# Sorted dynamics: first-layer weight fetches of both chunks ahead of the waits for rows, and the refinement scale folded into its weights

**Trace summary.** The page is one execution under the profiler, slowest core; times in us unless marked ns, Lnnn a source line. Parts: engine busy times, 40 slices in busy tenths (PEclk is TensorE's granted clock), DMA queues, the critical chain, the costliest instruction groups (busy, mean ns, idle before and its releaser), DMA issues. The chain is left out here.

```text
span 1647.3 us, 20401 instructions
## 1 busy us (share of the span) xinstructions
PE 1228.2 (75%) x5706; PEld 838.7 (51%) x5709; DVE 958.0 (58%) x1882; ACT 620.5 (38%) x1395; POOL 417.9 (25%) x374
## 2 busy tenths in 40 slices
PE   3549999989999989634798052506997989799782
PEld 2437777667777668622465051303554545455431
DVE  3677888758888644223544346501575756757571
ACT  1343333323333323212232021204575756767570
POOL 1432222102222013434200645261013021221303
PEclk9779999989999989757799575656698988999896
DMA  3001011001111052035000202243001011110100
GB/s 91 0 8 32 31 33 32 21 13 33 33 33 33 12 153 48 1 115 163 1 21 25 63 5 53 57 143 101 26 1 53 25 39 39 39 39 1 52 1 1
DMA packets 93369, 68.83 MB, mean 42 GB/s; under 512 B 13612, under 2 KB 88173, under 8 KB 93180
## 3 DMA queue, kind: packets, MB, share of 16 engines
q1 hardware_dynamic: 88444, 57.32, 12.1%
q0 software_dynamic: 4864, 10.76, 1.9%
HBM read 34.80 MB, written 20.93 MB: 34 GB/s over the span
## 5 line engine op out<-in xcount | busy, mean ns | idle before, releaser
L695 POOL TENSOR_TENSOR grad_h_hl<-grad_h,grad_h_hl 128x512 fp32r<-128x512 f32 x64 | 83.1, 1298 | 349.0 <-ACT grad_h_hl L674 349.0
L2275 PE MATMUL bank<-dyn_w,expert_hidden 128*128 x320 | 132.4, 496 | 0.0
L2396 DVE TENSOR_SCALAR softplus<-ctrl_b 128x1152 f32<-128x1152 f32 (+1 forms) x40 | 33.4, 836 | 119.5 <-ACT ctrl_b L2361 119.4
L682 ACT CAST grad_r_hl<-bank 128x128 fp32r<-128x128 f32 x64 | 17.0, 265 | 220.8 <-PE bank L645 220.8
L637 PEld LDWEIGHTS bank<-grad_hT,theta_proj 128*128 128x128 f32 x512 | 68.4, 195 | 6.1 <-ACT grad_hT L677 0.8
L637 PE MATMUL bank<-grad_hT,theta_proj 128*128 128x128 f32 x512 | 69.0, 279 | 0.0
L704 DVE SCALAR_TENSOR_TENSOR grad_s<-grad_sig,bank 128x512 f32<-128x512 f32 x64 | 44.0, 688 | 37.6 <-ACT grad_sig L668 37.6
L618 PE MATMUL bank<-grad_dval,grad_k 128*128 128x512 f32 x128 | 65.5, 593 | 0.0
L620 PE MATMUL bank<-grad_dgate,grad_k 128*128 128x512 f32 x128 | 65.4, 592 | 0.0
L2241 PE MATMUL bank<-kindT,dyn_b 12*128 12x128 bf16 x160 | 39.2, 245 | 34.4 <-issue 31.0
L2361 ACT COPY ctrl_b<-bank 128x128 f32<-128x128 f32 x240 | 64.6, 269 | 0.0
(11 more groups left out here) (483 smaller groups left out, 3512.9 us busy)
## 6 DMA issues: line engine op xcount, KB each, us to landing
tile_w<-expert_w_rows SPq DMA_DIRECT2D x80, 128.0 KB, 2.7
grad_kT<-kT SPq DMA_DIRECT2D x66, 128.0 KB, 2.0
token_rows_sorted<-zeros SPq DMA_DIRECT2D x1, 5440.0 KB
grad_k<-ktok SPq DMA_DIRECT2D x64, 64.0 KB, 1.8
w_natural<-L_ffn_w SPq DMA_DIRECT2D x16, 256.0 KB, 6.0
token_rows<-token_rows_sorted SPq DMA_DIRECT2D x10, 288.0 KB, 5.4
token_rows<-token_rows_sorted SPq DMA_DIRECT2D x10, 256.0 KB, 2.9
sorted_in<-zeros SPq DMA_DIRECT2D x1, 2496.0 KB
```

The lines of the kernel that those rows point to most:

```text
L695: nc.gpsimd.tensor_tensor(hp[a][:, 1, :], h[a][:, :], hp[a][:, 0, :], ALU.subtract).then_inc(m["h_low"], 1)
L2275: last = nc.tensor.matmul(cb[:, c0:CTRL], hp[u][:, s, cols], g.w2flat[:, at], start=False, stop=True)
```

**Starting point.**

| what | value |
|---|---|
| median of 3 runs | 1646.23 us |
| profiled execution, its span | 1649.15 us, 1647.3 us |
| PE, DVE, ACT, POOL busy | 1228.2, 958.0, 620.5, 417.9 us |
| PE's idle time ahead of L2241 that no recorded instruction ends, 1127 to 1600 us | 31.0 us in 4 waits |
| POOL 128x512 additions and products of the output, L2148, L2150, L2154 (x10 each) | 1379, 1266, 1305 ns |
| POOL subtraction of the mean, L1803, 128x512 | 1040 to 1171 ns |
| DVE reads of a 128x512 bank, L2400 | 689 ns |
| DVE's routing chain, first reduction to last cast | 1051.51 to 1074.90 us |
| fetch of a tile's first-layer weights, issue to landing | 2.7 us (median) |
| last state ready; last output store issued | 1613.75; 1641.11 us |

**Computes.**

```python
integrated, v = xf, 0
for _ in range(2):
    ctx = concat([integrated, v])
    shared_ctrl = gelu(ctx @ shared_w1 + shared_b1) @ shared_w2 + shared_b2
    ctrl = experts(ctx, top-2 indices, w1, b1, w2, b2)     # per token
    x_next, v_next = ...                                   # integrator on both controls, weighted
    halt = sigmoid(gelu(integrated @ halt_w1 + halt_b1) @ halt_w2 + halt_b2)
    integrated, v = integrated + halt * (x_next - integrated), v + halt * (v_next - v)
refined = gelu(integrated @ refine_w1 + refine_b1) @ refine_w2 + refine_b2
out = x + xf + integration_weight * refined                # x: residual
```

**Change tried.** SyncE now issues the weight fetches of both chunks of a round before it waits for anything of the refinement. The integration weight is multiplied into the refinement's second-layer weights and bias, and the scaled bias is added to the rows of the staging tile, all on GpSimd at the end of the routing stage. VectorE adds the refinement's product, straight from its bank, to the rows; ScalarE's copy and GpSimd's three operations are gone. VectorE's copies of the state no longer wait for the output. After the last round the refinement of chunk 0 stands ahead of the transposes of the last state.

```diff
@@ route_phase, gpsimd
                 pool.wait_ge(cut, 3)
+                pool.wait_ge(dyn_loaded, 16 * len(loads))
+                c.link(nc.gpsimd.tensor_tensor(g.rb2[:, :], g.rb2[:, :], g.iw[:, :], ALU.mult))
+                c.link(nc.gpsimd.tensor_tensor(g.rw2[:, :, :], g.rw2[:, :, :], g.iw[:, :].unsqueeze(1).to_broadcast([P, 2, P]),
+                                               ALU.mult))
+                pool.wait_ge(xr_ready, CHUNKS)
+                xs = g.stage[:, :, P + META:ROW]
+                c.link(nc.gpsimd.tensor_tensor(xs, xs, g.rb2[:, :].unsqueeze(1).to_broadcast([P, TILES, P]), ALU.add))
@@ dynamics_phase, order of the uses of bank Z
-    use(z_use, "state", LAST, 3)
     for u in range(2):
+        if u == 1:
+            use(z_use, "state", LAST, 3)
         for j in range(2):
             use(h_use, "refine", LAST, u, j)
         use(z_use, "refined", LAST, u)
@@ sync
-                for c in range(2 * ROUNDS):
-                    if c >= 2:
-                        sp.wait_ge(m["hid_done"], h_use[c // 2 - 1, 2 + c % 2, 1] + 1)
-                        weights(c)
-                        sp.wait_ge(m["out_ready"], c - 1)
-                    sp.dma_start(tiles(xr[c % 2][:, :]), sorted_rows(c, slice(P + META, ROW))).then_inc(xr_loaded[c % 2], 16)
+                for u in range(2):
+                    rows_to_add_to(0, u)
+                for i in range(1, ROUNDS):
+                    for u in range(2):
+                        sp.wait_ge(m["hid_done"], h_use[i - 1, 2 + u, 1] + 1)
+                        weights(i * 2 + u)
+                    for u in range(2):
+                        sp.wait_ge(m["z_read"], z_use["refined", i - 1, u] + 1)
+                        rows_to_add_to(i, u)
@@ gpsimd, output(i, u)
                     pool.wait_ge(m["z_read"], z_use["refined", i, u] + 1)
-                    ro = tiles(xT[u][:, :])
-                    nc.gpsimd.tensor_tensor(ro, ro, spread_row(g.rb2), ALU.add).then_inc(m["ro_order"], 1)
-                    pool.wait_ge(m["ro_order"], c * 2 + 1)
-                    nc.gpsimd.tensor_tensor(ro, ro, spread_row(g.iw), ALU.mult).then_inc(m["ro_order"], 1)
-                    pool.wait_ge(m["ro_order"], c * 2 + 2)
-                    pool.wait_ge(xr_loaded[u], 16 * (i + 1))
-                    wait(pool, stored[u], i * 16 * CT)
-                    nc.gpsimd.tensor_tensor(tiles(xx[u][:, :]), tiles(xr[u][:, :]), ro, ALU.add).then_inc(m["out_ready"], 1)
-                    pool.wait_ge(m["out_ready"], c + 1)
@@ tensor, end of the phase
-                state_of(LAST, 3)
                 for u in range(2):
+                    if u == 1:
+                        state_of(LAST, 3)
                     pe.wait_ge(m["z_read"], z_use["state", LAST, 2 + u] + 1)
@@ scalar
-                def refined(i, u):
-                    read_z(z_use["refined", i, u], xT[u][:, :])
...
-                            if (t, s) == (1, 0) and refined_in(i, n):
-                                refined(i - 1, n)
@@ vector
                 def state_of(i, n):
-                    if n < 2 and i > 0:
-                        dve.wait_ge(m["out_ready"], (i - 1) * 2 + n + 1)
                     read_z(z_use["state", i, n], xT[n % 2][:, :])
+
+                def refined(i, u):
+                    wait(dve, stored[u], i * 16 * CT)
+                    dve.wait_ge(xr_loaded[u], 16 * (i + 1))
+                    dve.wait_ge(m["z_done"], z_use["refined", i, u] + 1)
+                    nc.vector.tensor_tensor(xx[u][:, :], xr[u][:, :], Z[:, :], ALU.add).then_inc(m["z_read"], 1)
...
                             integrate(*behind(i, n))
                         if prepared_in(i, n) is not None:
                             meta(prepared_in(i, n))
+                        if refined_in(i, n):
+                            refined(i - 1, n)
                         clamp(o, u, slice(0, EARLY), SETS - 3)
...
                 integrate(LAST, 3)
+                refined(LAST, 0)
                 state_of(LAST, 3)
+                refined(LAST, 1)
```

More of the change, by code:

```diff
@@ L2016, in dynamics_phase @@
         "scattered", "z_done", "z_read", "hid_done", "hid_ready", "ctrl_done", "ctrl_read", "min_ready", "table_ready",
-        "exp_ready", "ln_ready", "xm_ready", "vel_ready", "state_ready", "meta_ready", "order", "ro_order", "out_ready")}
+        "exp_ready", "ln_ready", "xm_ready", "vel_ready", "state_ready", "meta_ready", "order")}
     sorted_loaded = [k.sem(f"sorted_loaded{c}") for c in range(2 * ROUNDS)]
@@ L2121, in weights, with rows_to_add_to @@
                                          ).then_inc(w1_loaded[c % 2], 16)
-                for c in range(2):
-                    weights(c)
+                def rows_to_add_to(i, u):
+                    sp.dma_start(tiles(xr[u][:, :]), sorted_rows(i * 2 + u, slice(P + META, ROW))).then_inc(xr_loaded[u], 16)
+                for u in range(2):
+                    weights(u)
                 sp.wait_ge(m["scattered"], 16 * TILES)
@@ L2378, in _ @@
                         refine_gelu(LAST, u, j)
-                    refined(LAST, u)
             @block.vector
```

**After the run.** Change in run time: -3.7%.

The changed kernel takes 1590.94 us, the median of 4 runs (1586.84 to 1595.0); the kernel before, run beside it, 1647.34 us (1645.22 to 1654.64). The ratio is 0.9633, with a 95% interval of 0.9594 to 0.9672: 56 us less. The profiled execution took 1592.87 us, its span is 1591.1 us, against 1647.3 us before.

What follows compares the result with a forecast made beforehand. TensorE was taken to run the dynamics almost without a gap, except for 7.99 us idle at step 1 of rounds 1 to 4. Sum: 1646 - 42 (step 1) - 11 (tail) + 7 (routing, additions) = 1600 us; 8 in 10 between 1584 and 1614.

Steps and rivals of the forecast that it cites:

- step 1 of rounds 1 to 4: Dynamics: with chunk 1's weight fetches issued earlier, step 1 falls from 31.80 to about 21 us, 42 us less in four.
- The tail: Last state to last store: chunk 0's refinement beside the last integration, one VectorE addition for chunk 1; about 11 us less.
- The routing stage: End of routing: GpSimd's 128x4096 addition takes 8 to 11 us beside VectorE's chain; 6 us taken as cost.
- VectorE's ten additions from the bank: Refinements: VectorE's additions of the product fall into its idle time, about 1 us in all.
- The rival: Dynamics: bank stays taken through an integration, TensorE waits, routing loses 11 us; about 1650 us; no chance of its own given.

**Why the prediction was right, and where it missed.**

The forecast was 1600 us, 46 us less; measured were 1590.94 us, 56 us less, inside the range of 1584 to 1614. The main cause is that TensorE no longer stands still for first-layer weights, since SyncE issues their fetches ahead of a row fetch that has to wait: that step, the second of the four of a round (step 1, counted from 0), got 44.4 us shorter in sum, of 56.2 us between the two traced spans. The mechanism was forecast. In the two traces the 10 us beyond the forecast come from TensorE's clock in other stages, which no term of the sum has, and of it 7.7 us, in the routing stage, are chance. (A round takes two chunks of 512 rows, 0 and 1, through four steps; the tail is the time from the last state to the last store.)

**The main cause, step 1 of rounds 1 to 4: right.** The forecast was that TensorE stands still there because SyncE issues chunk 1's weight fetches behind a row fetch that waits for GpSimd's output, that the start of the step would then be bounded by ScalarE's softplus and gelus, and that each step 1 would fall from 31.8 to about 21 us, 42 us in four (the two figures give 10.8 a round, 43 in four). In the traces TensorE's waits for these weights (31.0 us in 4) are gone, step 1 is 20.2 to 21.1 us, and the four together save 44.4 us: the 31.0 of the wait, and 13.4 more, while TensorE's mean granted clock in these steps rose from 0.78 or 0.79 to between 0.92 and 1.00. ScalarE's softplus, its table loads and its gelu stand in the chain in place of 7.68 us of "issue". With the fetch order of before put back into the changed kernel the wait returned, 17.7 us in 4, step 1 took 112.9 us in four rounds instead of 82.2, and the time was 0.979 of the kernel before instead of 0.963. With the new fetch order alone put into the kernel before, the waits were gone, and step 1 took 89.4 us in four rounds instead of 126.5.

**What the forecast left out: the rest of the change works on the same wait.** The new fetch order alone took 0.978 of the time before. The lighter refinement (one VectorE addition in place of GpSimd's three operations) with the old fetch order took 0.979: it shortens the wait from 31.0 to 17.7 us, and the tail. Neither alone is the 0.963 of both, and the two gains, 2.2 and 2.1%, add up to more than the 3.7% of both. With the fetch order alone, GpSimd's three operations fell beside the end of VectorE's integration, three VectorE operations took 1.64, 1.75 and 1.83 us instead of 0.69, 0.68 and 0.96, and in the traced execution step 2 ran at a mean granted clock of 0.76, 28 us instead of 22. With these operations left out as well, the three lengths were normal again and step 2 took 22 us in the traced execution, but there step 1 ran at 0.73 to 0.85 in three rounds, and the ratio was 0.971, about what the shorter tail explains. With three GpSimd additions that nothing reads put into the changed kernel, behind the integration, step 2 stayed at 21.9 us and the ratio was 0.967. In round 0, which has no output, step 2 fell to 0.75 in three traces of eight, one of them that of the changed kernel with these additions, whose later steps 2 all ran at 1.00. So why the clock fell with the fetch order alone is not settled, and GpSimd's operations are not shown to be the cause.

**The tail: right in size, half right in cause.** About 11 us were forecast from a chunk 0 that is refined beside the last integration and from GpSimd's operations that go. From the last state to the last store it went from 27.36 to 17.42 us, 9.9 less. With chunk 0's refinement put back behind the last state it was 19.04 us: most of the gain, 8.3 us, comes from the six operations, and 1.6 from the new place (3.4 against two other traces with the changed kernel's tail, where it took 15.69 us at a higher clock).

**The routing stage: the cost was right, but in the trace chance hid it.** The sum had 6 us for GpSimd's addition over 128x4096, as VectorE's chain stands still beside it. It stood still: a subtraction took 7.57 us instead of 0.43, and without the addition the time from the last logits (the router's outputs) to the first scatter (GpSimd's first store of sorted rows, with which the stage ends) fell from 32.01 to 24.87 us, 7.1 us. But the first scatter of the changed kernel came 0.6 us sooner than before, not later. From 1020 to 1040 us TensorE's granted clock was 0.50 (1.2 GHz) in the trace of before and 0.93 in that of after, on the same instructions, and the last logits came 7.7 us sooner. That is chance between executions: in three more kernels with the same routing stage as the changed one the clock there was 0.50, and the first scatter came at 1081.23, 1081.39 and 1085.90 us, 5 to 10 later than before. The step that failed is the sum that took TensorE's clock outside step 1 as the same before and after.

**The rest of the miss** is the same clock in other stages, and in part it goes the other way. Step 2 of rounds 1 to 4 was 6.2 us shorter in sum, because one of the four had run at 0.76 before; round 0 was 4.0 us longer with its scatter (its step 1 ran at 0.52 instead of 0.69). VectorE's ten additions from the bank cost 0.68 us each, and TensorE waits for one only in the tail (4.7 us, of which 4 are the integration before it).

**The rival**, that the bank with the refinement's product stays taken until VectorE has done a whole integration, and TensorE waits for it, did not come true: the addition of round 1's step 1 ended at 1255.6 us, and the transposes that need the bank started at 1256.5.

**What to carry to other kernels.**

A queue that issues in program order makes every transfer wait for the slowest thing that stands ahead of it: put those that are ready, and needed soonest, first, and read what the engine at the far end waits for then. Taking a wait away moves the work beside it; look which engines come to work at the same time in the new order, since VectorE's operations took 1.9 to 2.6 times as long beside GpSimd's here. Price a large GpSimd operation by what is left of it when a VectorE operation on the critical path comes beside it, even a small one: of 8.81 us the chain lost 4.9 to 7.2. And compare TensorE's granted clock stretch by stretch before giving a difference of two traces to the change.

**What was not expected of the hardware.**

A VectorE subtraction of 128x256 with two inputs in SBUF waited until GpSimd's 8.81 us addition was over (7.57 us instead of 0.43; 7.05, 7.05 and 5.37 in three more runs, where the addition had been at work for longer), while the reduction ahead of it, with one input, took its usual 0.42 us beside the same addition. The Trainium skill, SBUF — State Buffer, section "Who interferes with whom", says that a VectorE instruction with two SBUF inputs contends with a GpSimd instruction that reads SBUF, that the lock on the ports they share is exclusive, and that a VectorE instruction with at most one SBUF input, outside the two-port modes, does not contend. The trace agrees: the subtraction ended 0.29 us behind GpSimd's addition, at 1051.81 and 1051.52 us, and the reduction was not held up.

The granted clock of TensorE differed between executions of the same instructions, 0.50 or 0.93 from 1020 to 1040 us, and, between the rounds of one trace of the kernel before, 0.76 or 1.00 in step 2 of the dynamics. Each such lapse cost 6 to 8 us of some 1,600; two traces alone can therefore put a few microseconds on the wrong part.
